# Extra TensorE products in the last attention steps and behind them

## What was changed

`warm(count)` makes 2 x count products of 54 x 128 by 54 x 512 from a stack of the attention into the second halves, `m_ps[hh][:, 1]`, of the two `m_ps` tiles; nothing reads them and none signals. It is called once in each of steps 6 to 15 of the last group, behind that step's four score products, and with 4, 6 and 8 around the last products with v and the last transposes.

```diff
+WARM_FROM = 6
...
         self.turn(self.last, "out", 2 * GG - 1)
+        self.last_max = max(it[0] for items in self.steps for it in items if it[1] == "max")
...
+            def warm(count):
+                for _ in range(count):
+                    for hh in range(2):
+                        r = slice(hh * heads.BLOCK, hh * heads.BLOCK + heads.MAX_ROW)
+                        nc.tensor.matmul(m_ps[hh][:, 1], stack[0][r, 0, 0, 0, 0:P], stack[0][r, 0, 1, 0], start=True,
+                                         stop=True)
...
                     scores(g, st, 1)
                     for it in items[1:2]:
                         item(*it)
+                    if g == GG - 1 and st >= WARM_FROM:
+                        pe.wait_ge(max_free, 2 + plan.last_max + 1)
+                        warm(1)
...
+            warm(4)
             values(GG - 1, STEPS - 1)
+            warm(6)
             for it in plan.last:
                 item(*it)
+            warm(8)
```

## The computation

```python
h = _modulate(_ln(x), sh_msa, sc_msa)
qkv = (h @ w_qkv + b_qkv).reshape(B, N, 3, nh, hd).transpose(2, 0, 3, 1, 4)
q, k, v = (qkv[0], qkv[1], qkv[2])
attn = jax.nn.softmax(jnp.einsum('bhqd,bhkd->bhqk', q, k) * hd ** (-0.5), axis=-1)
o = jnp.einsum('bhqk,bhkd->bhqd', attn, v).transpose(0, 2, 1, 3).reshape(B, N, C)
x = x + g_msa[:, None, :] * (o @ w_proj + b_proj)
xn = _modulate(_ln(x), sh_mlp, sc_mlp)
...            # gates: top 2 of 4 experts
hmid = jax.nn.gelu(jnp.einsum('tc,ech->eth', xf, w1) + b1[:, None, :], approximate=True)
eo = jnp.einsum('eth,ehc->etc', hmid, w2) + b2[:, None, :]
return x + g_mlp[:, None, :] * moe
```

## The kernel as it stood

| what | us |
|---|---|
| three runs | 932.76, 937.58, 937.92 |
| median | 937.58 |
| profiled execution, its time | 935.8 |
| profiled execution, its span | 934.1 |

### Profiler output for the unedited kernel

The page is one execution under the profiler, slowest core; times in us unless marked ns, Lnnn a source line. Parts: engine busy times, 40 slices in busy tenths (PEclk is TensorE's granted clock), DMA queues, the critical chain, the costliest instruction groups (busy, mean ns, idle before and its releaser), DMA issues. The chain is left out here.

```text
span 934.1 us, 15252 instructions
## 1 busy us (share of the span) xinstructions
PE 829.1 (89%) x5111; PEld 555.0 (59%) x5111; DVE 569.0 (61%) x994; ACT 476.3 (51%) x975; POOL 339.3 (36%) x339
## 2 busy tenths in 40 slices
PE   4897799999999999999988885279999999999995
PEld 3693333433334333433322563179999999999995
DVE  3776778777787778778860494725545434434432
ACT  0451277677676777677777364344434333333331
POOL 6544321131202222110832077166546434434432
PEclk9897599999999999999999795589999999999998
DMA  8011401324131221303212495153332222222221
GB/s 222 11 54 33 87 2 24 78 89 93 22 78 36 48 60 23 71 12 85 78 52 70 116 290 160 52 144 87 69 62 38 42 43 46 34 43 45 35 34 20
DMA packets 56129, 62.73 MB, mean 67 GB/s; under 512 B 24056, under 2 KB 50534, under 8 KB 55480
## 3 DMA queue, kind: packets, MB, share of 16 engines
q1 hardware_dynamic: 46580, 47.27, 19.3%
q0 software_dynamic: 8400, 12.12, 7.9%
q10 hardware_dynamic: 1076, 2.36, 1.0%
HBM read 33.61 MB, written 15.46 MB: 53 GB/s over the span
## 5 line engine op out<-in xcount | busy, mean ns | idle before, releaser
L1074 DVE TENSOR_REDUCE negmax<-m_ps 128x2 f32<-128x1024 f32 x256 | 306.6, 1221 | 70.5 <-PE m_ps L1143 69.9
L1042 ACT ACTIVATE probs<-s_ps 128x512 f32<-128x512 f32 x512 | 269.8, 602 | 105.8 <-PE s_ps L1176 105.8
L1176 PE MATMUL s_ps<-stack 56*128 56x512 f32 x512 | 161.0, 478 | 20.3 <-ACT probs L1042 19.6
L1176 PEld LDWEIGHTS s_ps<-stack 56*128 56x128 f32 x512 | 65.3, 185 | 180.6 <-ACT probs L1042 152.1
L1143 PE MATMUL m_ps<-stack 54*128 54x512 f32 x512 | 136.7, 453 | 9.8 <-DVE negmax L1074 4.6
L1190 PE MATMUL o_ps<-probs,v_aug 128*19 128x512 f32 x1024 | 135.8, 602 | 6.3 <-ACT o_sb L1049 5.1
L2017 PE MATMUL gate_bank<-weights,ht_hi 128*128 x630 | 127.1, 296 | 0.4 <-DVE ht_lo L1913 0.4
L1993 PE MATMUL h_ps<-weights,xt_hi 128*128 x525 | 115.1, 350 | 5.2 <-DVE xt_hi L1906 5.2
L1003 POOL CAST parts<-proj_f 128x512 fp32r<-128x512 f32 x28 | 17.1, 610 | 257.0 <-ACT proj_f L1034 133.4
L1691 POOL DMA_INDIRECT out<-res,ido x35 | 56.9, 1627 | 140.7 <-DVE res L1935 140.7
L1739 ACT CAST ht_hi<-ht_ps 128x384 fp32r<-128x384 f32 x105 | 43.5, 488 | 119.6 <-PE ht_ps L2004 119.6
(11 more groups left out here) (214 smaller groups left out, 1119.7 us busy)
## 6 DMA issues: line engine op xcount, KB each, us to landing
stack<-parts SPq DMA_DIRECT2D x84, 144.0 KB
w_raw<-in_L_cond_w SPq DMA_DIRECT2D x9, 432.0 KB, 3.5
w_raw<-in_L_cond_w SPq DMA_DIRECT2D x9, 384.0 KB, 3.7
xn_scratch<-h SPq DMA_DIRECT2D x16, 192.0 KB, 4.1
x_in<-in_x SPq DMA_DIRECT2D x4, 576.0 KB, 9.4
o_scratch<-o_norm SPq DMA_DIRECT2D x16, 144.0 KB, 2.4
o_in<-o_scratch SPq DMA_DIRECT2D x16, 144.0 KB, 2.5
xr<-in_x SPq DMA_DIRECT2D x16, 144.0 KB, 3.1
```

The lines of the kernel that those rows point to most:

```text
L1042: nc.scalar.activation(probs[:, st % 2, h], s_ps[k % S_BANKS][:], ACT.Exp, scale=SCALE)\
L1074: nc.vector.tensor_reduce(negmax[:, half, first:first + count], m_ps[n % 2][:], AX.X, ALU.max, negate=True)\
L1176: nc.tensor.matmul(s_ps[k % S_BANKS][:], stack[s][r, j, 1, kt // QT, (kt % QT) * P:(kt % QT + 1) * P], stack[s][r, j, 0, half], start=True ...
```

## Expected

ScalarE's exponentials and the in-order TensorE queue pace the last ten steps, then a serial tail; TensorE at 1.2 GHz bounds the first tiles of `between`. Delay 5.0 less gain 4.1 is +0.9 us: 938.0 us, between 933.5 and 942.0.

## Measured

The edit saved 0.54% of the run time.

| | before | after |
|---|---|---|
| median of 11 runs, us | 936.14 (932.0 to 940.53) | 931.25 (927.11 to 932.9) |
| ratio, 95% interval | | 0.9946 (0.9923 to 0.9969) |
| profiled execution, time / span, us | 935.8 / 934.1 | 927.11 / 925.4 |

The kernel became faster by half a per cent, 4.9 us between the medians. The prediction had 938.0 us, 933.5 to 942.0: the time lies under the range.

The account below looks back on a forecast made before the run.

Parts of the forecast that it names:

- What TensorE waits for at the end of attention: Around the last products with v, transposes and block change: TensorE gaps of 1.17, 0.80, 2.37 us; extra products close them, clock holds.
- The gain: First tiles of `between`: three at 1.78 instead of 3.15 us as the clock holds, 4.1 us, all reaching the end.
- The cost: End of attention: 38 extra products at 0.22 us each, 8.4 us, less free gaps, leave 5.0 us of delay.
- the forecast's own subtraction: Last products with v to block change: 8.4 us of extra products less gaps of 1.17, 0.80 and 1.4 gives 5.0.
- The pairs in the steps: Last ten attention steps: exponentials and TensorE's in-order queue set the pace, gaps fit one pair, so `warm(1)` costs nothing.
- The range: Whole kernel: 933.5 to 942.0 us; within 1% at chance 0.92, faster by over 1% 0.03, slower by over 1% 0.05.
- The sum: Whole kernel: 5.0 us of delay less 4.1 us of gain, +0.9 us, a wash, predicted 938.0 us.

## Afterwards

### Why the prediction was wrong

**Main cause.** The change takes away a fall of TensorE's clock from 2.4 to 1.2 GHz that the kernel before had near the end of attention, at a cost of about 1 us. In all six traces of before the clock fell there: four times as the blocks changed, for 10.3 to 13.7 us; once just ahead of the last products with v, for 13.7 us; once in the last ten attention steps, for 37 us. In the trace of after it didn't fall there. From the last reduction ahead of the change to the bias product of the last tile in `between`, before took 74.3 to 82.3 us, 76.38 in the mean of six, and after 71.63: 4.75 us less, where 4.9 were measured between the medians. By parts of that stretch, in means: to the last products with v -1.4 us, from there to the first work of `between` +0.6, from there to the fifth tile -3.9, behind it 0.0. The close agreement of 4.75 and 4.9 is in part luck: without the one execution with 37 us the difference is 3.6 us. Two kernels with fewer extra products bear the cause out. With those behind the steps alone the stretch took 71.40 us and the kernel 933.46; with only the last 16 it took 70.69 and the kernel 932.86, against a median of 937.99 for 33 runs of before. Both traces were as late as before's ahead of that stretch, and in both the clock held.

**What TensorE waits for at the end of attention: right.** The prediction read gaps of 1.17, 0.80 and 2.37 us off the trace and expected the extra products to fill them and the clock to hold. It held. With only the 16 products at the block change left in, it held as well (ratio 0.9951, 0.9908 to 0.9994); with only the pairs in the steps left in, it fell again (0.9977, 0.994 to 1.0015). That these gaps are the only place of the fall was not so: in two of the six traces of before it came ahead of the 2.37 us.

**The gain: its size right at the block change, the count of tiles not.** Three tiles at 3.15 instead of 1.78 us, 4.1 us, were forecast; 3.9 us was the mean over the traces, 3.8 us in the one that the prediction read. In that one only two tiles took 3.15 us. The third took 2.22, 0.44 us to gain, and 0.60 us lay ahead of the first tile's bias product. Of before, beside the two at 526.67 and 529.82 us:

```profile
523.52 0.61 PE L1449 MATMUL y_ps<-bp,ones 64*128 64x288 f32 x1
...
532.04 0.40 PE L1449 MATMUL y_ps<-bp,ones 64*128 64x288 f32 x1
```

TensorE does bound those tiles, and the stretch behind them was 25.7 to 26.2 us in every trace, so the gain wasn't given back.

**The cost: the step that failed.** The prediction priced each extra product at 0.22 us, from a row of four such products in 0.98 us less a guessed drain, and so 38 products at 8.4 us and the delay at 5.0 us. They took 0.13 us each (16 in 2.11 us), and the delay was 1.0 us: 0.7 ahead of the last transposes, 0.3 at the block change. The price is most of the error: by their rows the 38 took 5.1 us, and the forecast's own subtraction would then leave 1.7. Of the other 0.7 us, 0.4 lie at the block change, where 0.60 us stayed behind the last extra product and not 1.0.

The products alternate between the upper and the lower half of the array's rows, 54 rows each. With both put into the same half 16 took 3.92 us, 0.24 each, and the first work of `between` came 5.3 us later than before, close to the forecast's 5.0. So two products in different halves run side by side, and the prediction had added them up one after another. The Trainium skill, TensorEngine Tiling (Array Packing), section Key Properties, states that different tiles of the array can load weights and multiply in parallel. The two measured times agree with it.

The row of 0.98 us was two such pairs end to end. In the same trace a single pair reads 0.50 us, and in an attention step the score product behind a pair begins 0.24 us after it:

```profile
92.88 0.50 PE L1143 MATMUL m_ps<-stack 54*128 54x512 f32 x2 [0.84 <-DVE negmax L1074]
...
480.85 0.40 PE L1143 MATMUL m_ps<-stack 54*128 54x512 f32 x2
481.09 0.40 PE L1176 MATMUL s_ps<-stack 56*128 56x512 f32 x1
```

**The pairs in the steps, priced at nothing: right.** The stretch with them was 30.88 us, without them 30.82.

**The range: a second step that was missing.** I took the one trace of before as what the kernel does. It was one of the milder executions. The longest low stretch began in steps where I saw no loss at all, and that run took 941.38 us. The 12 of 33 runs of before with 125 us or more on 1.2 GHz took 941.7 us in the mean, the 9 with 108.5 us or less 933.1; all 11 runs with the change had 104 us or less. Only one of those long ones was traced, so where the others lost their time is not shown. The Trainium skill, TensorE: Matmul & The Clock Gate, section What's actually happening, says that the number of products that one and the same kernel makes on the lower clock at its start differs from run to run. The six traces show such a spread at the end of attention, with 10.3 to 37 us for one program.

**The sum.** A change of +0.9 us was forecast and -4.9 measured. Of these 5.8 us 4.0 are the cost, and 1.4 the low time in the attention steps, which rests on one trace of six. The time of 938.0 us has two further slips: 937.58 + 0.9 is 938.5, and 937.58 was the median of three runs where eleven give 936.14.

**What stays open.** How the long low times go away. Of the 33 runs of before 15 had 120 us or more on 1.2 GHz, with the pairs in the steps alone 5 of 12, with the products behind the steps alone 1 of 12, with only the last 16 none of 8, with both products in one half of the rows none of 12, with the whole change none of 11. So the counts point to the products behind the steps, though the one traced fall of this kind began some 20 us ahead of them; no trace shows how. The times don't tell the variants apart: with the products behind the steps alone the kernel took 0.9956 of before (0.9927 to 0.9985), with the whole change 0.9946 (0.9923 to 0.9969).

And a part of the whole change's time may come from ahead of it. With both products in one half of the rows the kernel still took 0.9952 (0.9926 to 0.9979), although its trace loses 2.2 us against the mean of before in the stretch that the change acts on. This trace and that of the whole change reach that stretch at 480.61 and 481.20 us, those of before at 483.2 to 486.6, and have 34 us on 1.2 GHz ahead of 120 us where before has 38 to 48. The instructions don't differ there, and why was not tried.

### What to carry to other kernels

Where a stage starts with TensorE at its limit, look at the granted clock of its first microseconds, and at what TensorE does just ahead of it: 2.1 us of products into an idle bank during the block change cost 0.3 us here and saved about 4. Price such extra products by a long run of them, placed as they will be: products of 54 rows cost 0.13 us each when they alternated between the halves of the array's rows, and 0.24 in one half. And when runs of a kernel spread by 1%, compare their mean granted clocks before taking one trace as the kernel: the time that a change takes away may be in the executions that weren't traced. Look too at where each trace stands just ahead of the change, as two of the kernels here gained some microseconds before it.

### What the runs showed of the hardware

- The clock also fell behind work without a gap. With extra products in one half of the rows TensorE was busy 7.00 of 7, 4.00 of 4 and 4.00 of 4 us and then paused 0.6 us, and the clock fell at about 521.7 us; with the same products alternating between the halves it paused as long and the clock stayed. Each is one trace.
- Work didn't bring it back at once: in a run of before it stayed at 0.50 while TensorE was busy 5.00 of 5 us in `between`, and in another through attention steps in which TensorE was busy 9.48 of 10 us.
- The low stretch lasted 10.3, 13.7 or 37 us in executions of one and the same kernel, and about 7 us in one with the extra products in the steps alone and in one with all of them in one half of the rows.
- 16 products of 54 x 128 by 54 x 512 took 2.11 us when they alternated between two halves of the array's rows, and 3.92 us in one half, both at 2.4 GHz.
